# Two head attentions: groups of one head for groups of two, and a lead of 16 steps for 25

**Trace summary.** How to read it: one execution, slowest core, us unless ns; L and a number is a source line. 1 busy time by engine, 2 the same in 40 slices (tenths; PEclk the granted TensorE clock), 3 DMA queues, 4 the chain that set the end, 5 groups by cost and what they waited for, 6 DMA issues and landing times. The chain is left out here.

```text
span 2061.2 us, 30969 instructions
## 1 busy us (share of the span) xinstructions
PE 1642.8 (80%) x11260; PEld 846.9 (41%) x11260; DVE 1362.7 (66%) x1762; ACT 1043.8 (51%) x1780; POOL 491.7 (24%) x627
## 2 busy tenths in 40 slices
PE   4279989865599999968589697599999957796983
PEld 3057767754122222257357243212222223264761
DVE  3465666634699999644355554599999936486446
ACT  2366656633279999912222223359999931201222
POOL 0724444430144334225000000122332203000220
PEclk7589999987689999989699698679999977796996
DMA  4434444420232220045200000132221000100321
GB/s 164 139 124 138 146 136 128 136 90 1 27 41 37 38 40 20 14 118 175 79 0 1 0 0 0 17 39 29 30 30 21 10 4 21 45 1 3 117 88 41
DMA packets 82409, 117.89 MB, mean 57 GB/s; under 512 B 29264, under 2 KB 55888, under 8 KB 78704
## 3 DMA queue, kind: packets, MB, share of 16 engines
q1 hardware_dynamic: 63280, 98.54, 18.9%
q0 software_dynamic: 14656, 13.81, 2.2%
q10 hardware_dynamic: 4320, 3.55, 0.6%
HBM read 84.23 MB, written 22.39 MB: 52 GB/s over the span
## 5 line engine op out<-in xcount | busy, mean ns | idle before, releaser
L1304 ACT ACTIVATE slots<-psum 128x512 f32<-128x512 f32 x1024 | 556.4, 596 | 107.6 <-PE psum L1186 91.1
L1247 DVE TENSOR_REDUCE scratch<-psum 128x1 f32<-128x1024 f32 x512 | 587.1, 1216 | 26.3 <-PE psum L1172 24.4
L1172 PE MATMUL psum<-slots 48*128 48x512 bf16 x1024 | 333.1, 410 | 45.7 <-DMA slots<-experts 35.0
L1151 PE MATMUL psum<-slots 128*32 128x256 f32 x4096 | 326.9, 392 | 13.1 <-ACT slots L1160 13.1
L1186 PE MATMUL psum<-slots 51*128 51x512 bf16 x1024 | 312.7, 386 | 0.2
L798 PE MATMUL psum<-slots,experts 128*128 128x256 f32 x920 | 224.2, 401 | 11.4 <-ACT slots L870 11.4
L798 PEld LDWEIGHTS psum<-slots,experts 128*128 128x128 f32 x920 | 182.2, 203 | 46.9 <-ACT slots L870 14.6
L1172 PEld LDWEIGHTS psum<-slots 48*128 48x128 bf16 x1024 | 60.4, 95 | 287.2 <-DVE scratch L1247 198.4
L1151 PEld LDWEIGHTS psum<-slots 128*32 128x32 f32 x4096 | 82.4, 108 | 230.6 <-ACT slots L1304 120.8
L1224 POOL DMA_DIRECT2D slots<-scratch x256 | 144.9, 576 | 54.0 <-DVE scratch L1237 48.6
L2046 POOL DMA_INDIRECT results<-slots x76 | 72.8, 957 | 326.0 <-DVE slots L1909 236.3
(11 more groups left out here) (303 smaller groups left out, 2503.4 us busy)
## 6 DMA issues: line engine op xcount, KB each, us to landing
experts<-experts_in SPq DMA_DIRECT2D x23, 1026.0 KB, 5.0
experts<-experts_in SPq DMA_DIRECT2D x23, 384.0 KB, 3.2
experts<-experts_in SPq DMA_DIRECT2D x15, 578.0 KB, 3.9
slots<-slots SPq DMA_DIRECT2D x61, 129.0 KB, 3.0
experts<-experts_in SPq DMA_DIRECT2D x23, 320.0 KB, 3.0
slots<-experts SPq DMA_DIRECT2D x128, 48.0 KB
experts<-experts_in SPq DMA_DIRECT2D x23, 258.0 KB, 3.3
slots<-results SPq DMA_DIRECT2D x20, 256.0 KB, 4.3
```

The lines of the kernel that those rows point to most:

```text
L1151: last = nc.tensor.matmul(kit.bank(7)[32 * j:32 * j + 32, at:at + CH // 2], v[:, KT * b + t, h:h + 2, :], probs[:, (4 * g + j) % RING, at: ...
L1172: last = nc.tensor.matmul(kit.bank(2 * (n % 2) + c), qs[rows, r, t * P:(t + 1) * P], ks[rows, r, c * CH:(c + 1) * CH], start=True, stop=True)
L1247: nc.vector.tensor_reduce(neg_max[:, p % 2, a, t:t + 1], wide_a(n), AX.X, ALU.max, negate=True).then_inc(maxed, 1)
L1304: nc.scalar.activation(probs[:, u % RING, :], bank_b(u), ACT.Exp, scale=scale).then_inc(exped, 1)
```

**Timings so far.**

| | before |
|---|---|
| median of 3 runs | 2062.01 us (2055.57 to 2065.5) |
| the profiled execution's own time | 2063.06 us |
| its span | 2061.2 us |
| busy: PE, DVE, ACT, POOL | 1642.8, 1362.7, 1043.8, 491.7 us |
| L1247, reductions of both attentions | 587.1 us, 512 of 1216 ns (median) |
| L1304, exponentials of both attentions | 556.4 us, 1024 of 596 ns |
| L1237, transposes of the maxima | 64; in the middle, pairs of them begin at 698.00 and 716.46 us |
| L1224, placements: issue to landing | 1.6 / 1.9 / 3.5 us (least, median, most) |
| first and second attention, first matmul to last division | 545.19 to 888.21 us; the second ends at 1673.28 us |

**Task.**

```python
# layer 1 (its sequences are the 2 x 1024 tokens)
q, k, v = (x @ Wq), (x @ Wk), (x @ Wv)          # each to (n, s, 16, 8)
attn = softmax(einsum('nqhd,nkhd->nqkh', q, k) * scale, axis=-2)
z = einsum('nqkh,nkhd->nqhd', attn, v)
return x + z.reshape(n, s, d) @ Wout
# layer 3, inside its expert block
hn = layernorm(x, ln1_g, ln1_b)
q, k, v = (hn @ wq + bq), (hn @ wk + bk), (hn @ wv + bv)
attn = softmax(einsum('bhqd,bhkd->bhqk', q, k) / sqrt(8), axis=-1)
x = x + einsum('bhqk,bhkd->bhqd', attn, v) @ wo + bo
```

**Patch.** Heads go one by one: a group is 8 tiles of one head and not 16 tiles of a pair. Heads 0 and 1 lie in the upper half of TensorE's rows, 2 and 3 in the lower, and so on, so that a step's two score products again use different halves. The lead `AHEAD` is 16 steps for 25. The value sums of a head lie as four query quarters of 256 columns in bank 7; ScalarE copies them once per head (128 x 256) and SyncE stores a head by 4 DMAs that carry values and denominators together. Maxima are split, transposed and placed per head. The last 32 rows of denominators are inverted by ScalarE (Ln, then Exp with scale -1) and not by VectorE's reciprocal.

```diff
     v = flat_slots(kit, values, 2).rearrange("p (j h n) -> p j h n", h=HEADS, n=2 * DH)
+    v_values = flat_slots(kit, values, 2).rearrange("p (j h d x) -> p j h d x", h=HEADS, d=DH, x=2)
...
                 act.wait_ge(tile_ready, 4 * g + 4)
-                nc.scalar.activation(v[:, 4 * g:4 * g + 4, :, 0:DH], kit.bank(g).rearrange("p (j h n) -> p j h n", j=4, n=DH),
+                nc.scalar.activation(v_values[:, 4 * g:4 * g + 4, :, :, 0], kit.bank(g).rearrange("p (j h n) -> p j h n", j=4, n=DH),
...
     scale = 1.0 / float(np.sqrt(np.float32(DH)))
-    pairs = [(b, h) for b in range(BATCH) for h in range(0, HEADS, 2)]
-    n_pairs = len(pairs)
-    PAIR_TILES = 2 * KT
-    n_tiles = PAIR_TILES * n_pairs
-    AHEAD = PAIR_TILES + 9
-    LAG = 2
+    heads = [(b, h) for b in range(BATCH) for h in range(HEADS)]
+    n_heads = len(heads)
+    n_tiles = KT * n_heads
+    AHEAD = 2 * KT
+    LAG = 4
     RING = 16
+    QUARTER = SEQ // 4
+    HELD = 2 * STACKS
...
-    evac = kit.slot(sums)[:, 0:2 * CH].rearrange("p (r t) -> p r t", t=CH)
+    evac = kit.slot(sums)[:, 0:2 * QUARTER].rearrange("p (r t) -> p r t", t=QUARTER)
...
+    out_and_den = kit.slots[:, out:sums + 2:sums + 1 - out, :]
+    neg_max = kit.scratch[:, 0:4 * KT].rearrange("p (r n) -> p r n", n=KT)
+    max_rest = kit.scratch[:, 32:32 + 4 * KT].rearrange("p (r n) -> p r n", n=KT)
...
-        stacked = [st.sem(f"stacked{r}") for r in range(STACKS)]
+        stacked = [[st.sem(f"stacked{half}{r}") for r in range(STACKS)] for half in range(2)]
...
+        logged, last_inverted = st.sem("logged"), st.sem("last_inverted")
...
-        def tile(n):
-
-            p, at = divmod(n, PAIR_TILES)
-            return p, at % 2, at // 2
-
-        def weigh(pe, g, part):
-
-            p, _, t = tile(2 * g)
-            b, h = pairs[p]
-            at = part * (CH // 2)
-            if part == 0:
-                pe.wait_ge(exped, 4 * (g + 1))
-                if t == 0 and p > 0:
-                    pe.wait_ge(evacuated, p)
+        def place(g):
+
+            return g // 2 % 2, (g // 4 * 2 + g % 2) % STACKS
+
+        def weigh(pe, m):
+
+            g, t = divmod(m, KT)
+            b, h = heads[g]
+            pe.wait_ge(exped, 2 * (m + 1))
+            if t == 0 and g > 0:
+                pe.wait_ge(evacuated, g)
             for j in range(4):
-                last = nc.tensor.matmul(kit.bank(7)[32 * j:32 * j + 32, at:at + CH // 2], v[:, KT * b + t, h:h + 2, :],
-                                        probs[:, (4 * g + j) % RING, at:at + CH // 2],
-                                        start=t == 0 and at == 0, stop=t == KT - 1 and at > 0)
+                at = j % 2 * QUARTER
+                last = nc.tensor.matmul(kit.bank(7)[32 * j:32 * j + 32, 0:QUARTER], v[:, KT * b + t, h - h % 2:h - h % 2 + 2, :],
+                                        probs[:, (2 * m + j // 2) % RING, at:at + QUARTER], start=t == 0, stop=t == KT - 1)
             last.then_inc(summed, 1)
 
...
+        def take(act, g):
+            act.wait_ge(summed, KT * (g + 1))
+            if g >= 2:
+                act.wait_ge(stored[g % 2], 16 * 4 * (g // 2))
+            nc.scalar.activation(evac[:, g % 2], kit.bank(7)[:, 0:QUARTER], ACT.Copy).then_inc(evacuated, 1)
...
             def wide_scores(n, c):
 
-                p, a, t = tile(n)
-                r, rows = p % STACKS, slice(GROUP * a, GROUP * a + PAIR_ROWS)
+                g, t = divmod(n, KT)
+                half, r = place(g)
+                rows = slice(GROUP * half, GROUP * half + PAIR_ROWS)
                 if t == 0 and c == 0:
-                    pe.wait_ge(stacked[r], 16 * 4 * PARTS * (p // STACKS + 1))
+                    pe.wait_ge(stacked[half][r], 16 * 2 * PARTS * (g // HELD + 1))
                 if n >= 2 and c == 0:
                     pe.wait_ge(maxed, n - 1)
...
-                    pe.wait_ge(placed[a], 16 * 4 * (p + 1))
+                    pe.wait_ge(placed[g % 2], 16 * 4 * (g // 2 + 1))
...
-                if m >= 2 * LAG:
-                    weigh(pe, m // 2 - LAG, m % 2)
-            for g in range(n_tiles // 2 - LAG, n_tiles // 2):
-                for part in range(2):
-                    weigh(pe, g, part)
+                if m >= LAG:
+                    weigh(pe, m - LAG)
+            for m in range(n_tiles - LAG, n_tiles):
+                weigh(pe, m)
...
-            for p in range(n_pairs):
-                r = p % 2
-                part = [max_parts[:, r, :, KT * j:KT * j + KT] for j in range(PARTS)]
-                pool.wait_ge(maxed, PAIR_TILES * (p + 1))
-                if p >= 2:
-                    pool.wait_ge(max_turned, 2 * (p - 1))
+            for g in range(n_heads):
+                r = g % 4
+                part = [max_parts[:, r, KT * j:KT * j + KT] for j in range(PARTS)]
+                pool.wait_ge(maxed, KT * (g + 1))
+                if g >= 4:
...
-                for a in range(2):
-                    pool.wait_ge(max_turned, 2 * p + a + 1)
-                    at = GROUP * a + PAIR_ROWS
-                    rows = qs[at:at + PARTS, p % STACKS, :].rearrange("p (n b t) -> p n b t", n=KT, t=SQ)
-                    for b in range(P // SQ):
-                        nc.gpsimd.dma_start(rows[:, :, b, :], turned[SQ * b:SQ * b + PARTS * KT, r, a]).then_inc(placed[a], 16)
-                if scatter is not None:
-                    scatter.tile(p)
+                pool.wait_ge(max_turned, g + 1)
+                half, slot = place(g)
+                at = GROUP * half + PAIR_ROWS
+                rows = qs[at:at + PARTS, slot, :].rearrange("p (n b t) -> p n b t", n=KT, t=SQ)
+                for b in range(P // SQ):
+                    nc.gpsimd.dma_start(rows[:, :, b, :], turned[SQ * b:SQ * b + PARTS * KT, r]).then_inc(placed[g % 2], 16)
+                if scatter is not None and g % 2 == 1:
+                    scatter.tile(g // 2)
...
-                    turn(p - 1)
+                g, t = divmod(n, KT)
+                if t == 0 and g >= 4:
+                    dve.wait_ge(max_split, g - 3)
+                if t == 2 and g >= 1:
+                    turn(g - 1)
                 dve.wait_ge(scores_a, n + 1)
-                nc.vector.tensor_reduce(neg_max[:, p % 2, a, t:t + 1], wide_a(n), AX.X, ALU.max, negate=True).then_inc(maxed, 1)
-            turn(n_pairs - 1)
-
...
-            for step, (b, last, rows) in enumerate([(0, half - 1, slice(0, P)), (1, n_pairs - 3, slice(0, 96)),
-                                                    (1, n_pairs - 1, slice(96, P))]):
+                nc.vector.tensor_reduce(neg_max[:, g % 4, t:t + 1], wide_a(n), AX.X, ALU.max, negate=True).then_inc(maxed, 1)
+            turn(n_heads - 1)
+
+
+
+            for step, (b, last, rows) in enumerate([(0, HEADS - 1, slice(0, P)), (1, n_heads - 5, slice(0, 96))]):
                 for r in range(2):
-                    dve.wait_ge(stored[r], 16 * 8 * ((last - r) // 2 + 1))
+                    dve.wait_ge(stored[r], 16 * 4 * ((last - r) // 2 + 1))
                 inv, sums_v = den[rows, b * SEQ:(b + 1) * SEQ], kit.slot(out)[rows, b * SEQ:(b + 1) * SEQ]
                 nc.vector.reciprocal(inv, inv).then_inc(inverted, 1)
                 dve.wait_ge(inverted, step + 1)
                 nc.vector.tensor_tensor(sums_v, sums_v, inv, ALU.mult)
+            dve.wait_ge(last_inverted, 1)
+            rows, of = slice(96, P), slice(SEQ, TOK)
+            nc.vector.tensor_tensor(kit.slot(out)[rows, of], kit.slot(out)[rows, of], den[rows, of], ALU.mult)
...
-            def stack(p):
-
-                b, h0 = pairs[p]
-                if p >= STACKS:
-                    sp.wait_ge(scores_b, 2 * PAIR_TILES * (p - STACKS + 1))
-                for a in range(2):
-                    h, at = h0 + a, GROUP * a
-                    of = slice(DH * h, DH * h + DH)
-                    for j, n in TERMS:
-                        rows = slice(at, at + DH * n)
-                        part = split[of, 0, j:j + 1, b * SEQ:(b + 1) * SEQ].broadcast_to([DH, n, SEQ])
-                        sp.dma_start(qs[rows, p % STACKS, :], part).then_inc(stacked[p % STACKS], 16)
-                        sp.dma_start(ks[rows, p % STACKS, :], split[of, 1, 0:n, b * SEQ:(b + 1) * SEQ]).then_inc(stacked[p % STACKS], 16)
-                        at += DH * n
-
-            def store(p):
-                b, h0 = pairs[p]
-                sp.wait_ge(evacuated, p + 1)
+            def stack(g):
+
+                b, h = heads[g]
+                half, r = place(g)
+                at = GROUP * half
+                if g >= HELD:
+                    sp.wait_ge(scores_b, 2 * KT * (g - HELD + 1))
+                of = slice(DH * h, DH * h + DH)
+                for j, n in TERMS:
+                    rows = slice(at, at + DH * n)
+                    part = split[of, 0, j:j + 1, b * SEQ:(b + 1) * SEQ].broadcast_to([DH, n, SEQ])
+                    sp.dma_start(qs[rows, r, :], part).then_inc(stacked[half][r], 16)
```

(143 more changed lines are left out.)

**Outcome.** The kernel now needs 1.2% less time.

The change makes the kernel faster, by less than the sum said: 2030.16 us (median of 4 runs, 2028.37 to 2032.23) against 2058.79 us before, measured beside it (median of 4, 2049.62 to 2065.5). The ratio is 0.9875, with a 95% interval of 0.9848 to 0.9901; that is 26 us less by the ratio and 28.6 us by the medians. The time lies within the range that was forecast, 6 us above the 2024 us that was named. The profiled execution took 2029.37 us, its span is 2027.5 us.

A forecast was written before the change was run, and what follows sets the result against it. VectorE's reductions were taken to set the middle's pace, 18.32 us per pair. Savings of 4.3, 9.9, 2.6 and 4.2 less 1.4 gave 19.6 us per attention, 38 taken for both: 2024 us, range 2014 to 2040.

The forecast's parts named there:

- Start: Start of each attention: the first group needs 6 issues instead of 12, at 0.72 us each, 4.3 us sooner.
- Lead: Lead of each attention: falls from 25 steps to 16; nine fewer steps at the drain's pace give back 9.9 us.
- End: End of each attention: four fewer stores save 2.6 us, two activations instead of the reciprocal save 4.2 us.
- Middle: Middle of each attention: 16 more copies on ScalarE cost 1.4 us per attention.
- ScalarE just passes VectorE: Middle, per pair: ScalarE's 32 exponentials and two copies of about 0.46 us take 18.55 us, just above VectorE.
- The strongest way to the other side: Maxima placements under the shorter lead: 7.0 us through queueing would lose 1.3 us per head, 2107 us; slower 0.03.

**Why the direction was right and the gain came out smaller.**

The kernel got faster because the two attentions have less at their ends, as forecast: above all the lead, nine steps of about 1.15 us each (10.3 us per attention), then a shorter end (7.2 us), an earlier start (4.3 us) and a slightly quicker middle (2.6 us). The change gave 26 to 29 us where the sum said 38 to 39. The main cause of the smaller gain: SyncE issues the stacks of 14 heads (the DMAs that lay ready the rows of q and k, 84 in all) before the first stores. ScalarE now copies the sums out of bank 7 once per head, and the third copy needs the buffer of those stores at 593.3 us, while they go out at 595.15 us and release it at 599.4 us. It cost 10.4 us in the first attention and 9.5 us in the second. Moving the stores to six heads behind the stacks ("early stores" below), and nothing else, brought the kernel from 2030.16 to 2006.78 us and the two stages from 679.9 to 660.1 us. Where the prediction's terms stand, per attention:

- Start, 6 issues instead of 12, forecast 4.3 us: right, 10.30 us from first issue to first matmul became 6.01 us.
- Lead, nine steps at the 1.10 us of the drain (the last steps, with no reductions left), forecast 9.9 us: right. With early stores, eight steps put back (with the heads laid alternately in the halves of TensorE's rows) cost 9.2 us, 1.15 us a step, so nine are worth 10.3 us. But with late stores these same steps were worth nothing: the changed kernel with a lead of 24 took 2025.91 us, since the longer lead carries the third copy past the landing of the stores.
- End, four fewer stores and Ln with Exp for the reciprocal, forecast 6.8 us: right, 15.15 us became 7.99 us, 7.2 us less. The reciprocal put back cost 4.4 us. (The prediction's own figures, 6.55 us less two activations of 1.1 us, give 4.35 us; it wrote 4.2.)
- Middle, 16 more copies on ScalarE, forecast 1.4 us slower: wrong in sign. The pair went from 18.46 to 18.30 us, 2.6 us less over 16 pairs. The step that failed was "ScalarE just passes VectorE", which counted a copy at 0.46 us with its gap. In the changed kernel the next exponential begins 0.26 us after a copy does (584.05 and 584.31 us), and VectorE is busy for 18.00 of 18.00 us, ScalarE for 17.41. The old pair was held up by TensorE's value sums waiting for the one copy of 512 columns: with half of that copy, the kernel before took 18.29 us. TensorE's waits sum to as much in both kinds, 13.1 us before and 13.9 us with early stores, but one is 0.44 us before and 0.22 us with the small copies. It may be that the short waits vanish in the slack of the other engines and the long one does not; these numbers fit that, but no run shows it.
- These four terms sum to 24.4 us, where the prediction had 19.6. Early stores gave 23.2 us over before (353.2 to 330.0), so the terms account for it but for 1.2 us, which stay unassigned.
- The strongest way to the other side, placements of the maxima arriving too late for the lead of 16: it did not happen. TensorE's matmuls idled 0.3 us in all for them, issue to landing was 1.6 / 1.8 / 3.6 us.
- The step that was missing: the sum took SyncE's issue rate for the start and for the last stores, but never asked when the first stores come. In the kernel before they stood behind even more, the stacks of 8 pairs in 96 issues, part of which also waited for stack buffers to come free; they went out later, at 621.09 us, and were still early enough for the third copy (SyncE, then ScalarE):

```profile
621.09 4.32 SPq L1287 DMA_DIRECT2D slots<-slots  x6
```

```profile
636.11 0.60 ACT L1160 ACTIVATE slots<-psum 128x512 f32<-128x512 f32 x1
```

The change brought the stores forward by 26 us and the third copy by 43, to 593.3 us: 28 us because three heads of 9.15 us stand ahead of it and not three pairs of 18.46 us, and the rest by the shorter lead and the earlier start. The numbers for it stood in the profile: 84 x 0.73 us is 61 us after 534.9 us, which is 596 us.

That the time fell within the forecast range is in part luck. Two errors stood against each other: the four terms were too small by 4.8 us per attention, 9.6 us in all, and the queue order, counted at nothing, took 19.9 us.

Part of the loss was TensorE's clock, not the wait. Before the hole its granted clock was 1.00, that is 2.4 GHz; in the hole it idled (0.59 us busy in 7 us), and in the 11 us after it the granted clock was 0.57 on average, though TensorE was busy all the time. Read in shorter stretches it was 0.50, the lower level of 1.2 GHz, from 597.0 to 609.0 us and 1.00 again from 609.5 us. The steps took 1.98 us for 1.10, and 4.2 us were lost beyond the wait. In the second attention it was 0.50 from 1368.6 to 1373.0 us and 1.00 from 1374.5 us, and only 2.15 us were lost. With the hole removed the same stretch stood at 1.00. The Trainium skill says in "TensorE: Matmul & The Clock Gate", section "Part 1: The HAM clock gate (the 'warmup' mystery)", that the array runs at half rate after idling and at the full rate again once it has been busy; the trace agrees, with 0.50 up to 609.0 us and 1.00 from 609.5 us on. The Trainium skill also says in "DMA: Bandwidth & Descriptors", section "Anatomy of one DMA — SWDGE (gpsimd) path", that a wait on a semaphore is made by the issuing sequencer and not by the DMA engines; that section tells it of GpSimd's DMAs, but SyncE's issues here agree: with early stores SyncE issues nothing from 589.96 to 591.94 us, until the copy begun at 591.53 us is done. In the changed kernel the stores' own wait, for a copy at 574.90 us, had long been met at 595.15 us; what held them was their place in SyncE's program.

**What to carry to other kernels.**

When a change brings a consumer forward, recompute for every engine that issues DMAs in program order when it reaches the DMA that the consumer waits for: issues ahead of it times the measured time of one, from the start of the stage. A queue order that was hidden by slack is part of the price of removing that slack, and the cheap remedy here was to issue the release (the stores) early and the prefetch (the stacks) behind it. The cost of such a hole is the hole plus the steps at the lower clock behind it.

**What the runs showed of the hardware.**

- An idle stretch of 6.4 us on TensorE cost 4.2 us beyond the wait through the clock, in a stretch that ran at full clock before (569 to 593 us) and after; in the second attention one of 7.6 us cost 2.15 us beyond the wait. The longer hole cost less: the full clock was back sooner after it.
- One ScalarE copy of 128x512 from PSUM took 0.60 us, one of 128x256 0.39 us. TensorE waited 0.44 us for each large copy and 0.22 us for each small one, and two small ones held up a pair of heads less: 18.30 us against 18.46 us.
- SyncE took 0.73 us from one stack issue to the next (84 in 61.2 us), and a store ready since 575 us stood behind them until 595.15 us.
- Ln and Exp of 32x1024 took 1.05 us each and their table load 1.28 us, against 6.55 us for the reciprocal of the same data on VectorE.
